# The second layer of a two-layer language-model tower: score products on 64 rows instead of 128, four key copies instead of eight

## The chip, the cores and the metric

The kernel runs on one core of a Trainium2 chip. The metric is the device time of one execution in microseconds (us), of which three were taken. A core has TensorE (PE; its weight loads are listed apart as PEld), VectorE (DVE), ScalarE (ACT), GpSimd (POOL) and SyncE (SP, which issues transfers). They run their own instruction streams and wait for each other through semaphores.

## The reference

16 sequences of 512 tokens, 128 values each, pass through an embedding and four blocks, each added to what it reads: h = h + block(layernorm(h)). The first two blocks (a recurrent network with a windowed attention, and a retrieval of expert rows) are the first layer and stay as they are. The last two are the second layer:

- The first attention ("a") has 8 heads of 64. Queries, keys and values are projections of the normed rows; queries and keys are turned by position (rope: x times a cosine plus the pairwise swapped x times a sine). Then softmax(q k / 8) v, and an output projection.
- The second attention ("f") has 8 heads of 16. Its input passes a convolution of three taps over the tokens; then queries, keys and values with a bias, scores, of each row's 512 scores only the 16 largest are kept, softmax over these, times v, and an output projection.

```python
attn = jnp.einsum('bhnd,bhmd->bhnm', q, k) * scale          # a: 8 heads of 64
logits = jnp.einsum('bmd,bpd->bmp', qd * scale, kd)         # f: 8 heads of 16
_, idx = lax.top_k(logits, TOPK)                            # 16 of 512
```

## The kernel before

`layer0` takes about 63% of the span and writes its result to a tensor in device memory. `layer1` then takes the 16 sequences one after the other. A sequence has 4 blocks of 128 query rows and 8 heads: 32 units of work for each attention. A unit is one head of one block: a score product of 128 query rows by 512 keys into one of three PSUM banks (`SC`), a softmax, four turns of 128 x 128 on PE (`AT`, `FT`), and four products with the values (`AO`, `FO`).

The order on each engine is written out by hand. `walk` goes through 32 steps per sequence, and at each step through a list of tasks of that engine, each with a lag. The two attentions are interleaved: step t works on unit t of "a" and, 42 steps behind (`UNITS + F_LAG`), on a unit of "f" of the sequence before. PE's order in a step is: the score product of "a" (`a_s`, L1398), the score product of "f" (`f_sc`, L1453), ends of blocks, a "piece", then AO (L1407), FO (L1464), the turns AT and FT (both L1421). Pieces are what prepares a sequence: normalisation, 16 projections with the rope factors (steps 12 to 27, L1354 on PE and `rotate`, L1631, on DVE), four value projections (L1363), and for "f" in steps 5, 7, 8 and 9 the turn of its input (L1372), the query projection (L1377), the key projection (L1381) and the value projection (L1386). All of these use one PSUM bank, `R`, so one waits for the one before to be read out.

DVE has the row maxima of "a" (L1661), the search for the 16 largest of "f" (two MAX8 with two MATCH_REPLACE8, L1667 to L1680), its mask (L1689), and the pieces. ACT has the two exponentials (L1531, L1547), the evictions of the turned weights (L1537, L1553) and pieces.

How the keys are padded. PE contracts over 128 rows (partitions). For "a", `q_t` holds two heads in the 128 rows of each of 4 slots. `k_t` has a slot for each of the 8 heads, filled in the 64 rows of that head and zero in the other 64: the product over 128 rows then takes only that head from `q_t`. The zeros are written once at the start by POOL (L1302). The keys of a pair of heads come out of `rotate` as two addends in `turned`; POOL adds them in `rope_adds` (L1323) twice, once for each half, into two slots. For "f" all 8 heads of 16 lie in the 128 rows of `q_f`; `f_k` (L1525) copies the projected keys eight times on ACT, each multiplied per row by a column of `head_rows`, which is one in the 16 rows of that head and zero elsewhere. `f_vals` on PE waits for all eight copies, as it overwrites `R`.

What follows a step in the code: `rope_added` counts POOL's adds, three per pair of heads, 12 per sequence; PE's first `a_s` of a sequence and DVE's `rotate` wait for it. `kf_ready` counts the copies.

Of the kernel before, what the change touches and what calls it, by code (L numbers as in the profile page):

```python
# [16 lines left out]
ALU = mybir.AluOpType  # L17
ACT = mybir.ActivationFunctionType
# [5 lines left out]
P = 128  # L24
B, T, D = 16, 512, 128
# [9 lines left out]
H = 8  # L35
# [9 lines left out]
CH = T // P  # L45
UNITS = CH * H
DH, HD = 64, 16
F_LAG = 10
ROPE_THETA = 10000.0
RSQRT_SEED = float(0x5F3759DF)  # L50


def wait_apart(eng, met, *waits):


    values = [v if isinstance(v, int) else eng.to_reg(v) for _, v in waits]
    eng.wait_ge(*met)
    for (sem, _), value in zip(waits, values):
        eng.wait_ge(sem, value)


class Steps:
# [18 lines left out]
    def wait(self):  # L81
        self.wait_lag(0)
# [984 lines left out]
def layer1(nc, d, hidden, out):  # L1067
# [5 lines left out]
    with ExitStack() as ctx:  # L1073
        def sb(name, shape, dt=F32):
            return ctx.enter_context(nc.sbuf_tensor(name, shape, dt))

        def pair(name, shape, dt=F32):
            return [sb(f"{name}_seq{j}", shape, dt) for j in range(2)]
# [16 lines left out]
        f_bv = sb("f_bv", [P, P])  # L1095
        f_wo = sb("f_wo", [P, P])
        f_bo = sb("f_bo", [P, P])
        head_rows = sb("head_rows", [P, H])
        f_bk = sb("f_bk", [P, H])
        h_a = pair("h_a", [P, CH, P])  # L1100
        u_a = sb("u_a", [P, CH, P])
        sq = sb("sq", [P, P])
# [7 lines left out]
        nt_f = sb("nt_f", [P, 3, CH])  # L1110
        xn_t = sb("xn_t", [P, T])
        q_t = pair("q_t", [P, 4, T])
        k_t = pair("k_t", [P, H, T])
        v_a = pair("v_a", [P, CH, T])
        turned = sb("turned", [P, 3, T])
        a_nmax = sb("a_nmax", [P, 2])
# [10 lines left out]
        x_c = sb("x_c", [P, T])  # L1127
        x_f = sb("x_f", [P, T])
        q_f = pair("q_f", [P, T])
        k_f = pair("k_f", [P, H, T])  # L1130
        v_f = pair("v_f", [P, CH, H, HD + 1])
        top_a = sb("top_a", [P, 2, TOP])
        top_b = sb("top_b", [P, 2, TOP])
# [21 lines left out]
        rope_added = sem("rope_added")  # L1155
# [4 lines left out]
        proj_used = sem("proj_used")  # L1160
# [20 lines left out]
        kf_ready = sem("kf_ready")  # L1181
# [24 lines left out]
        LOADS = 16 * (len(consts) + len(spread))  # L1206
# [21 lines left out]
        def walk(b, par, tasks, pieces, own=None):  # L1228
# [4 lines left out]
            for t in range(UNITS):  # L1233
                for task in tasks:
# [13 lines left out]
        def wait(eng, sem, value):  # L1248

            if not isinstance(value, int) or value > 0:  # L1250
                eng.wait_ge(sem, value)

        def score_bank(t, branch):
            return SC[(2 * t + (branch == "f")) % 3]

        def bank_before(b, x):

            c = x % 3
            while True:
# [36 lines left out]
        @block.gpsimd  # L1296
        def _(pool):
            pool.memset(u_t[:, :], 0.0).then_inc(cleared, 1)
            for v in v_f:
                pool.memset(v[:, :, :, :], 1.0).then_inc(cleared, 1)  # L1300
            for v in k_t:
                pool.memset(v[:, :, :], 0.0).then_inc(cleared, 1)  # L1302
            pool.wait_ge(cleared, 5)

            def residual_f(s, par):

                wait_apart(pool, (weights_in, LOADS), (h1_ready, CH * (s + 1)),
                           *(() if isinstance(s, int) and s < 2 else ((out_ready, CH * (s - 1)),)))
                pool.tensor_tensor(h_f[par][:, :, :], h1[:, :, :], f_bo[:, :].unsqueeze(1).to_broadcast([P, CH, P]), ALU.add
                                   ).then_inc(hf_ready, 1)  # L1310

            def rope_adds(s, par):

                for j in range(4):

                    wait_apart(pool, (weights_in, LOADS), (proj_used, 16 * s + 4 * j + 2),
                               *(((rope_added, 12 * s + 3 * j),) if j or not isinstance(s, int) or s else ()))
                    pool.tensor_tensor(q_t[par][:, j, :], q_t[par][:, j, :], turned[:, 0, :], ALU.add).then_inc(rope_added, 1)  # L1318
                    wait_apart(pool, (weights_in, LOADS), (proj_used, 16 * s + 4 * j + 4))
                    for e in range(2):  # L1320
                        half = slice(e * DH, (e + 1) * DH)
                        wait_apart(pool, (weights_in, LOADS), (rope_added, 12 * s + 3 * j + 1 + e))
                        pool.tensor_tensor(k_t[par][half, 2 * j + e, :], turned[half, 2, :], turned[half, 1, :], ALU.add  # L1323
                                           ).then_inc(rope_added, 1)

            def one(b, par):
                if there(b - 1):
                    residual_f(b - 1, 1 - par)
                if there(b + 1):
                    rope_adds(b + 1, 1 - par)  # L1330

            rope_adds(0, 0)
            rounds(pool, one)


        @block.tensor
        def _(pe):
# [43 lines left out]
                pe.matmul(R[:, :], f_wqkv[:, 1, :], x_f[:, :], start=True, stop=True).then_inc(f_proj, 1)  # L1381

            def f_vals(s, par):
                pe.wait_ge(kf_ready, H * (s + 1))
                for c in range(CH):
                    m = pe.matmul(R[:, c * P:(c + 1) * P], x_f[:, c * P:(c + 1) * P], f_wqkv[:, 2, :],  # L1386
                                  start=(c == 0), stop=True, skip_group_check=True)
                m.then_inc(f_vproj, 1)

            def a_s(s, u, par):  # L1390
                c, h = divmod(u, H)
                if u == 0:
                    pe.wait_ge(v_ready, CH * (s + 1))
                    pe.wait_ge(rope_added, 12 * (s + 1))
                before = bank_before(s, 2 * u)
                if before:
                    pe.wait_ge(*before)
                pe.matmul(score_bank(u, "a")[:, :], q_t[par][:, h // 2, c * P:(c + 1) * P], k_t[par][:, h, :],  # L1398
                          start=True, stop=True).then_inc(a_scores, 1)

            def a_v(s, u, par):
# [42 lines left out]
                m.then_inc(a_outed, 1)  # L1444

            def f_sc(s, u, par):
                c, h = divmod(u, H)
                if u == 0:
                    pe.wait_ge(qf_ready, s + 1)
                    pe.wait_ge(kf_ready, H * (s + 1))  # L1450
                t = (u + F_LAG) % UNITS
                pe.wait_ge(*bank_before(s + 1 + (u + F_LAG) // UNITS, 2 * t + 1))
                pe.matmul(score_bank(t, "f")[:, :], q_f[par][:, c * P:(c + 1) * P], k_f[par][:, h, :],  # L1453
                          start=True, stop=True).then_inc(f_scores, 1)

            def f_v(s, u, par):
                c, h = divmod(u, H)
# [3 lines left out]
                if h == 0:  # L1461
                    wait(pe, f_norm, CH * s + c)
                for j in range(CH):
                    m = pe.matmul(FO[:, h * (HD + 1):(h + 1) * (HD + 1)], f_pt[:, u % 2, j, :], v_f[par][:, j, h, :],  # L1464
                                  start=(h == 0 and j == 0), stop=(j == CH - 1), skip_group_check=True)
                m.then_inc(f_pv, 1)

            def f_turn(s, u, par):
# [27 lines left out]
        def _(act):  # L1496
# [68 lines left out]
            act.wait_ge(cleared, 5)  # L1565
            act.wait_ge(weights_ready, 1)
            for _, _, f in pre_a:
                f(0, 0)
# [4 lines left out]
        def _(dve):  # L1573
# [49 lines left out]
            def rotate(j, w):  # L1623

                def f(s, par):
                    dst = (q_t[par][:, j, :], turned[:, 0, :], turned[:, 2, :], turned[:, 1, :])[w]
                    dve.wait_ge(proj, 16 * s + 4 * j + w + 1)
                    if w:

                        wait(dve, rope_added, 12 * s + 3 * j - (2 if w == 1 else 0))  # L1630
# [104 lines left out]
            dve.wait_ge(cleared, 5)  # L1735
            for _, _, f in pre_a:
                f(0, 0)
            own.wait()
# [61 lines left out]
def shape_constants():  # L1800
# [5 lines left out]
    pe = np.zeros((T, D), np.float32)  # L1806
# [4 lines left out]
    half = slots // 2  # L1811
# [9 lines left out]
    for k, c in enumerate(CYCLES):  # L1821
# [23 lines left out]
```

## Time and profile before

| | |
|---|---|
| three runs | 8795.09, 8792.36, 8765.94 us; median 8792.36 us |
| the profiled execution, first to last instruction | 8782.5 us |
| PE busy | 7318.8 us, 83% |
| DVE busy | 6654.6 us, 76% |
| ACT busy | 3807.2 us, 43% |
| POOL busy | 4344.1 us, 49% |
| second layer begins | about 5518 us |

Busy time is what an engine spends in its instructions; PE's ends are modelled, so that instructions which follow one another closely overlap in the lists. A matmul of 32-bit numbers stands as two records for one product over 128 rows. PEclk is the TensorE clock that was granted, as a share of 2.4 GHz; 0.5 is its lower level of 1.2 GHz. In a row of waits, "A <- B" says that A's engine sat idle until B ended.

### The profile page before, as it was taken

To read this page: it belongs to the slowest core of one execution; us is meant where nothing else is said; L and a number is where in the kernel's file an instruction comes from. 1 tells how busy PE (TensorE), PEld (TensorE's weight loads), DVE (VectorE), ACT (ScalarE), POOL (GpSimd) and SP (SyncE) were. 2 spreads that over 40 slices of the span, in tenths; PEclk is the share of its full clock that TensorE was granted. 3 is DMA by queue.
4 is the path that set the end of the run, shared out by engine and by line. 5 is a ranking of instruction groups with operands and counts; after the bars stand their busy time and mean duration, and the time that the engine had idled before them with its cause. 6 is when DMAs were issued, how large, how long until landed. Compare 5 with 4: busy or idle time off the path is not lost. (4 is left out here: it accounts for less than half of the span.)

```text
span 8782.5 us, 150117 instructions
## 1 busy us (share of the span) xinstructions
PE 7318.8 (83%) x43392; PEld 6312.4 (72%) x43392; DVE 6654.6 (76%) x30393; ACT 3807.2 (43%) x11122; POOL 4344.1 (49%) x4445
## 2 busy tenths in 40 slices
PE   7888888788878878878778784689999999889997
PEld 7787787777777777777777774366666666666675
DVE  5777777777777777777777775377788878878888
ACT  3444444444444444444444442244444444444443
POOL 2777777777777777777777777200000000000000
PEclk7676776777777777777777776799999999999998
DMA  2333333333333333333333333000000000000000
GB/s 63 103 103 104 103 104 104 101 104 102 103 103 103 104 102 103 104 102 103 104 103 104 103 102 103 26 3 3 5 3 4 3 4 5 3 4 4 5 2 3
DMA packets 240514, 574.51 MB, mean 65 GB/s; under 512 B 71216, under 2 KB 106032, under 8 KB 239536
## 3 DMA queue, kind: packets, MB, share of 16 engines
q0 software_dynamic: 198656, 541.33, 21.4%
q1 hardware_dynamic: 41136, 25.90, 1.0%
q14 instruction: 555, 4.55, 0.2%
q8 instruction: 167, 2.74, 0.1%
HBM read 558.56 MB, written 8.39 MB: 65 GB/s over the span
## 5 line engine op out<-in xcount | busy, mean ns | idle before, releaser
L392 POOL DMA_INDIRECT rows<-experts_dram,idx_of x4096 | 3988.9, 974 | 1269.9 <-issue 1249.4
L546 PE MATMUL S<-rows,weights_diag_of 128*128 128x128 f32 x6144 | 1014.6, 342 | 322.6 <-ACT weights_diag_of L706 316.0
L942 DVE CUSTOM_DVE_ANT_0 rows<-rows,q_tok_of 128x128 f32<-128x128 f32 x4096 | 969.0, 286 | 364.3 <-DMA rows<-experts_dram,idx_of 363.9
L546 PEld LDWEIGHTS S<-rows,weights_diag_of 128*128 128x128 f32 x6144 | 986.0, 256 | 349.4 <-ACT weights_diag_of L706 315.7
L442 PEld LDWEIGHTS nr_bank<-h_t_of,w_hh 128*128 128x128 f32 x8192 | 1069.4, 209 | 217.9 <-DVE h_t_of L839 176.1
L442 PE MATMUL nr_bank<-h_t_of,w_hh 128*128 128x16 f32 x8192 | 1063.4, 272 | 149.1 <-DVE h_t_of L839 148.3
L706 ACT ACTIVATE weights_diag_of<-ident,val 128x128 f32<-128x128 f32 x3072 | 918.1, 389 | 30.3 <-DVE val L957 30.3
L1531 ACT ACTIVATE a_p<-SC,a_nmax 128x512 f32<-128x512 f32 x512 | 352.9, 689 | 1326.7 <-DVE a_nmax L1661 1326.7
L1318 POOL TENSOR_TENSOR q_t_seq<-q_t_seq,turned 128x512 f32<-128x512 f32 x64 | 80.9, 1264 | 1513.4 <-DVE turned L1631 1383.4
L1667 DVE MAX8 top_a<-SC 128x8 f32<-128x512 f32 x512 | 357.4, 698 | 470.9 <-PE SC L1453 454.7
L1407 PEld LDWEIGHTS AO<-v_a_seq,a_pt 128*128 128x128 f32 x4096 | 563.7, 203 | 198.3 <-issue 185.7
L442 PE MATMUL z_bank<-h_t_of,w_hh 128*128 128x16 f32 x4096 | 614.0, 284 | 0.0
L1464 PE MATMUL FO<-v_f_seq,f_pt 128*128 128x17 f32 x4096 | 568.4, 272 | 14.6 <-ACT f_pt L1553 14.6
L442 PEld LDWEIGHTS z_bank<-h_t_of,w_hh 128*128 128x128 f32 x4096 | 579.9, 218 | 0.0
L1464 PEld LDWEIGHTS FO<-v_f_seq,f_pt 128*128 128x128 f32 x4096 | 550.5, 208 | 39.6 <-ACT f_pt L1553 33.6
L1398 PE MATMUL SC<-k_t_seq,q_t_seq 128*128 128x512 f32 x1024 | 561.1, 632 | 11.8 <-issue 10.1
L637 ACT ACTIVATE tr<-r_in 128x64 f32<-128x64 f32 x512 | 131.8, 257 | 974.9 <-DVE r_in L820 974.9
L1407 PE MATMUL AO<-v_a_seq,a_pt 128*128 128x64 f32 x4096 | 547.9, 280 | 2.0 <-ACT a_pt L1537 2.0
L1453 PE MATMUL SC<-k_f_seq,q_f_seq 128*128 128x512 f32 x1024 | 547.3, 617 | 0.0
L1323 POOL TENSOR_TENSOR k_t_seq<-turned 64x512 f32<-64x512 f32 x128 | 161.4, 1261 | 579.2 <-DVE turned L1631 570.1
L1537 ACT COPY a_pt<-AT 128x512 f32<-128x512 f32 x512 | 300.4, 587 | 230.8 <-PE AT L1421 230.7
L1547 ACT ACTIVATE f_e<-SC,f_nmax 128x512 f32<-128x512 f32 x512 | 354.6, 693 | 100.6 <-DVEq L1678 98.5
(219 smaller groups left out, 14901.7 us busy)
## 6 DMA issues: line engine op xcount, KB each, us to landing
rows<-experts_dram,idx_of POOLq DMA_INDIRECT x4096
pe_rows<-pe_dram SPq DMA_DIRECT2D x64, 64.0 KB, 1.9
hidden<-h_of SPq DMA_DIRECT2D x64, 64.0 KB
h_a_seq<-hidden SPq DMA_DIRECT2D x16, 256.0 KB, 2.8
out<-f_out SPq DMA_DIRECT2D x16, 256.0 KB, 2.3
w_qkv<-qkv_dram SPq DMA_DIRECT2D x1, 1280.0 KB, 5.4
emb<-tok_w_dram,tile_ids POOLq DMA_INDIRECT x64, 2.5
rope<-rope_dram SPq DMA_DIRECT2D x1, 1024.0 KB, 7.9
```

Source lines behind the costliest of these rows:

```text
L392: pool.indirect_dma_start(out=rows[:, j, :], out_offset=None, in_=d["experts"], in_offset=bass.IndirectOffsetOnAxis(ap=idx[par][:, j:j + 1 ...
L442: m = pe.matmul(out[:, k * B:(k + 1) * B], w_hh[:, c:c + P], prev[:, k, :], start=(k == 0 and g != 0), stop=True, skip_group_check=True)
L546: m = pe.matmul(S[0][:, 0:P], weights_diag[g % 2][:, j, :], rows[:, g * GS + j, P:2 * P], start=(g == 0 and j == 0), stop=(g == UP_GROUPS ...
L706: nc.scalar.activation(weights_diag[g % 2][:, j % GS, :], ident[:, :], ACT.Copy, scale=val[:, j:j + 1]).then_inc(diag_ready, 1)
L942: own.mark(V.tensor_tensor_reduce(row, row, q_tok[par][:, :], 1.0, 0.0, ALU.mult, ALU.add, xd[:, g * GS + j:g * GS + j + 1]))
L1398: pe.matmul(score_bank(u, "a")[:, :], q_t[par][:, h // 2, c * P:(c + 1) * P], k_t[par][:, h, :], start=True, stop=True).then_inc(a_scores, 1)
L1407: m = pe.matmul(AO[:, h * DH:(h + 1) * DH], a_pt[:, u % 2, j, :], v_a[par][:, j, h * DH:(h + 1) * DH], start=(h == 0 and j == 0), stop=(j ...
L1453: pe.matmul(score_bank(t, "f")[:, :], q_f[par][:, c * P:(c + 1) * P], k_f[par][:, h, :], start=True, stop=True).then_inc(f_scores, 1)
L1464: m = pe.matmul(FO[:, h * (HD + 1):(h + 1) * (HD + 1)], f_pt[:, u % 2, j, :], v_f[par][:, j, h, :], start=(h == 0 and j == 0), stop=(j == ...
L1531: nc.scalar.activation(a_p[:, u % 2, :], score_bank(u, "a")[:, :], ACT.Exp, bias=a_nmax[:, u % 2:u % 2 + 1], accum_out=a_sum[:, u:u + 1]). ...
L1547: nc.scalar.activation(f_e[:, u % 2, :], score_bank((u + F_LAG) % UNITS, "f")[:, :], ACT.Exp, bias=f_nmax[:, u % 2:u % 2 + 1]).then_inc(f_ ...
L1667: own.mark(V.max(top_a[:, u % 2, :], score_bank((u + F_LAG) % UNITS, "f")[:, :]))
```

## The change

The keys of "a" are no longer padded: `k_t` has 4 slots of two heads, like `q_t`, and the product is taken over the 64 rows of its head in both. POOL adds the key addends of a pair in one instruction over 128 rows, so `rope_added` counts 8 per sequence; the memset of `k_t` goes. For "f" there are four copies of the keys instead of eight (`PARTS`): copy e keeps the rows of head e and of head e + 4, which lie in different halves of the rows, and the product is taken over the 64 rows of the half in which its head lies. The heads of "f" are taken in the order 0, 4, 1, 5, 2, 6, 3, 7 so that the half changes from unit to unit as it does in "a": the two products of a step use the same half.

```diff
+F_HEADS = (0, 4, 1, 5, 2, 6, 3, 7)
+PARTS = 4
-        k_t = pair("k_t", [P, H, T])
+        k_t = pair("k_t", [P, 4, T])
-        k_f = pair("k_f", [P, H, T])
+        k_f = pair("k_f", [P, PARTS, T])
-            for v in k_t:
-                pool.memset(v[:, :, :], 0.0).then_inc(cleared, 1)
-            pool.wait_ge(cleared, 5)
+            pool.wait_ge(cleared, 3)
...
                     pool.tensor_tensor(q_t[par][:, j, :], q_t[par][:, j, :], turned[:, 0, :], ALU.add).then_inc(rope_added, 1)
-                    wait_apart(pool, (weights_in, LOADS), (proj_used, 16 * s + 4 * j + 4))
-                    for e in range(2):
-                        half = slice(e * DH, (e + 1) * DH)
-                        wait_apart(pool, (weights_in, LOADS), (rope_added, 12 * s + 3 * j + 1 + e))
-                        pool.tensor_tensor(k_t[par][half, 2 * j + e, :], turned[half, 2, :], turned[half, 1, :], ALU.add
-                                           ).then_inc(rope_added, 1)
+                    wait_apart(pool, (weights_in, LOADS), (proj_used, 16 * s + 4 * j + 4),
+                               (rope_added, 8 * s + 2 * j + 1))
+                    pool.tensor_tensor(k_t[par][:, j, :], turned[:, 2, :], turned[:, 1, :], ALU.add
+                                       ).then_inc(rope_added, 1)
...
-                pe.matmul(score_bank(u, "a")[:, :], q_t[par][:, h // 2, c * P:(c + 1) * P], k_t[par][:, h, :],
+                half = slice(h % 2 * DH, (h % 2 + 1) * DH)
+                pe.matmul(score_bank(u, "a")[:, :], q_t[par][half, h // 2, c * P:(c + 1) * P], k_t[par][half, h // 2, :],
                           start=True, stop=True).then_inc(a_scores, 1)
...
-                c, h = divmod(u, H)
+                c, n = divmod(u, H)
+                h = F_HEADS[n]
+                half = slice(h // PARTS * DH, (h // PARTS + 1) * DH)
...
-                pe.matmul(score_bank(t, "f")[:, :], q_f[par][:, c * P:(c + 1) * P], k_f[par][:, h, :],
+                pe.matmul(score_bank(t, "f")[:, :], q_f[par][half, c * P:(c + 1) * P], k_f[par][half, h % PARTS, :],
                           start=True, stop=True).then_inc(f_scores, 1)
...
-                for h in range(H):
-                    nc.scalar.activation(k_f[par][:, h, :], R[:, :], ACT.Identity, scale=head_rows[:, h:h + 1],
-                                         bias=f_bk[:, h:h + 1]).then_inc(kf_ready, 1)
+                for e in range(PARTS):
+                    nc.scalar.activation(k_f[par][:, e, :], R[:, :], ACT.Identity, scale=head_rows[:, e:e + 1],
+                                         bias=f_bk[:, e:e + 1]).then_inc(kf_ready, 1)
...
-        "head_rows": (head[:, None] == np.arange(H)).astype(np.float32),
+        "head_rows": (head[:, None] % PARTS == np.arange(PARTS)).astype(np.float32),
```

The other lines follow: `head_rows` and `f_bk` have 4 columns, the waits on `rope_added`, `kf_ready` and `cleared` have the new counts, and `f_v` takes the values of the head in the new order.

## Rows read from the trace of the kernel before

**Rows 1.** The page: the span in 40 slices, busy tenths.

```profile
PE   7888888788878878878778784689999999889997
POOL 2777777777777777777777777200000000000000
```

**Rows 2.** Windows: length, busy time of each engine (instructions), PEclk, DMA share, GB/s.

```profile
200.00:5600.00 5400.00, 4275.69 (x26348) 4036.24 (x26347) 4045.33 (x23614) 2270.69 (x7883) 4044.20 (x4194) 0.73 0.35 102
7000.00:7200.00 200.00, 182.67 (x1034) 135.73 (x1034) 160.10 (x404) 94.66 (x196) 16.73 (x13) 0.93 0.01 4
```

**Rows 3.** The chain of waits, one smooth step: start, us, what.

```profile
7001.75 0.86 PE SC L1398 x2
7002.61 0.86 PE SC L1453 x2
7003.47 0.86 PE R L1354 x2
7004.32 0.84 PE AO L1407 x8
7005.16 0.85 PE FO L1464 x8
7006.02 0.48 PE AT L1421 x4
7006.50 0.44 PE FT L1421 x4
```

**Rows 4.** Waits of DVE in the second layer: total us, times, longest.

```profile
DVE top_a L1667 <- PE SC L1453: 454.7, 352, 5.3
```

**Rows 5.** Waits of PE in the second layer: total us, times, longest.

```profile
PE R L1386 <- ACT k_f_seq L1525: 76.5, 16, 5.7
```

**Rows 6.** Timeline around two waits for the key copies: start, us, what [idle before].

```profile
6912.06 5.46 ACT L1525 ACTIVATE k_f_seq<-R,f_bk,head_rows 128x512 f32<-128x512 f32 x8
6917.56 2.07 PE L1386 MATMUL R<-f_wqkv,x_f 128*128 128x128 f32 x8 [4.93 <-ACT k_f_seq L1525]
6927.18 0.60 PE L1436 MATMUL AT<-ident,a_o 128*128 128x128 f32 x4
...
8642.33 1.16 PE L1386 MATMUL R<-f_wqkv,x_f 128*128 128x128 f32 x8 [3.76 <-ACT k_f_seq L1525]
8643.33 1.67 PE L1464 MATMUL FO<-v_f_seq,f_pt 128*128 128x17 f32 x8
```

**Rows 7.** Windows of PE alone around 6917: length, busy, PEclk, DMA.

```profile
6918.00:6920.00 2.00, 2.00 (x12) 0.50 0.03 8
6926.00:6928.00 2.00, 2.00 (x11) 0.88 0.00 0
```

**Rows 8.** Timeline of PE behind waits of about two us.

```profile
6254.98 2.07 PE L1398 MATMUL SC<-k_t_seq,q_t_seq 128*128 128x512 f32 x2 [2.10 <-issue]
7047.16 1.12 PE L1398 MATMUL SC<-k_t_seq,q_t_seq 128*128 128x512 f32 x2 [1.99 <-issue]
5723.76 1.12 PE L1377 MATMUL R<-x_f,f_wqkv 128*128 128x512 f32 x2 [2.55 <-DVE x_f L1650]
5724.72 1.55 PE L1407 MATMUL AO<-v_a_seq,a_pt 128*128 128x64 f32 x8
```

**Rows 9.** Groups of POOL in the second layer: count, busy, mean ns, idle before.

```profile
L1323 POOL TENSOR_TENSOR k_t_seq<-turned 64x512 f32<-64x512 f32 x120 | 151.3, 1261 | 560.9 <-DVE turned L1631 552.3
L1318 POOL TENSOR_TENSOR q_t_seq<-q_t_seq,turned 128x512 f32<-128x512 f32 x60 | 75.8, 1264 | 1480.1 <-DVE turned L1631 1350.2 <-issue 129.9
```

**Rows 10.** Timeline at the start of the second layer.

```profile
5519.99 6.97 POOL L1302 MEMSET k_t_seq<- 128x4096 f32 x2
5530.24 1.55 DVE L1730 TENSOR_SCALAR w_qkv<-w_qkv,gamma 128x2560 f32<-128x2560 f32 x1 [13.68 <-DMA f_bo<-f_bo_dram]
```

**Rows 11.** Line L1398: duration ns min/median/max; timeline of the product behind 7047.16.

```profile
L1398 PE MATMUL SC<-k_t_seq,q_t_seq x1024: 592/595/1220, 5602.1 to 8587.0; 128*128 128x512 f32 x171
7048.12 1.02 PE L1453 MATMUL SC<-k_f_seq,q_f_seq 128*128 128x512 f32 x2
```

More of the change, by code:

```diff
@@ L1097, in layer1 @@
         f_bo = sb("f_bo", [P, P])
-        head_rows = sb("head_rows", [P, H])
-        f_bk = sb("f_bk", [P, H])
+        head_rows = sb("head_rows", [P, PARTS])
+        f_bk = sb("f_bk", [P, PARTS])
         h_a = pair("h_a", [P, CH, P])
@@ L1316, in rope_adds @@
                     wait_apart(pool, (weights_in, LOADS), (proj_used, 16 * s + 4 * j + 2),
-                               *(((rope_added, 12 * s + 3 * j),) if j or not isinstance(s, int) or s else ()))
+                               *(((rope_added, 8 * s + 2 * j),) if j or not isinstance(s, int) or s else ()))
                     pool.tensor_tensor(q_t[par][:, j, :], q_t[par][:, j, :], turned[:, 0, :], ALU.add).then_inc(rope_added, 1)
-                    wait_apart(pool, (weights_in, LOADS), (proj_used, 16 * s + 4 * j + 4))
-                    for e in range(2):
-                        half = slice(e * DH, (e + 1) * DH)
-                        wait_apart(pool, (weights_in, LOADS), (rope_added, 12 * s + 3 * j + 1 + e))
-                        pool.tensor_tensor(k_t[par][half, 2 * j + e, :], turned[half, 2, :], turned[half, 1, :], ALU.add
-                                           ).then_inc(rope_added, 1)
+                    wait_apart(pool, (weights_in, LOADS), (proj_used, 16 * s + 4 * j + 4),
+                               (rope_added, 8 * s + 2 * j + 1))
+                    pool.tensor_tensor(k_t[par][:, j, :], turned[:, 2, :], turned[:, 1, :], ALU.add
+                                       ).then_inc(rope_added, 1)
             def one(b, par):
@@ L1383, in f_vals @@
             def f_vals(s, par):
-                pe.wait_ge(kf_ready, H * (s + 1))
+                pe.wait_ge(kf_ready, PARTS * (s + 1))
                 for c in range(CH):
@@ L1393, in a_s @@
                     pe.wait_ge(v_ready, CH * (s + 1))
-                    pe.wait_ge(rope_added, 12 * (s + 1))
+                    pe.wait_ge(rope_added, 8 * (s + 1))
                 before = bank_before(s, 2 * u)
@@ L1446, in f_sc @@
             def f_sc(s, u, par):
-                c, h = divmod(u, H)
+                c, n = divmod(u, H)
+                h = F_HEADS[n]
+                half = slice(h // PARTS * DH, (h // PARTS + 1) * DH)
                 if u == 0:
                     pe.wait_ge(qf_ready, s + 1)
-                    pe.wait_ge(kf_ready, H * (s + 1))
+                    pe.wait_ge(kf_ready, PARTS * (s + 1))
                 t = (u + F_LAG) % UNITS
                 pe.wait_ge(*bank_before(s + 1 + (u + F_LAG) // UNITS, 2 * t + 1))
-                pe.matmul(score_bank(t, "f")[:, :], q_f[par][:, c * P:(c + 1) * P], k_f[par][:, h, :],
+                pe.matmul(score_bank(t, "f")[:, :], q_f[par][half, c * P:(c + 1) * P], k_f[par][half, h % PARTS, :],
                           start=True, stop=True).then_inc(f_scores, 1)
             def f_v(s, u, par):
-                c, h = divmod(u, H)
+                c, n = divmod(u, H)
+                h = F_HEADS[n]
                 if u == 0:
@@ L1460, in f_v @@
                 pe.wait_ge(f_t_ready, UNITS * s + u + 1)
-                if h == 0:
+                if n == 0:
                     wait(pe, f_norm, CH * s + c)
@@ L1464, in f_v @@
                     m = pe.matmul(FO[:, h * (HD + 1):(h + 1) * (HD + 1)], f_pt[:, u % 2, j, :], v_f[par][:, j, h, :],
-                                  start=(h == 0 and j == 0), stop=(j == CH - 1), skip_group_check=True)
+                                  start=(n == 0 and j == 0), stop=(j == CH - 1), skip_group_check=True)
                 m.then_inc(f_pv, 1)
@@ L1564, in _ @@
             nc.scalar.preload_act_table_set("exp_and_others")
-            act.wait_ge(cleared, 5)
+            act.wait_ge(cleared, 3)
             act.wait_ge(weights_ready, 1)
@@ L1628, in f @@
                     if w:
-                        wait(dve, rope_added, 12 * s + 3 * j - (2 if w == 1 else 0))
+                        wait(dve, rope_added, 8 * s + 2 * j - (1 if w == 1 else 0))
                     V.tensor_tensor(dst, R[:, :], rope[:, w, :], ALU.mult).then_inc(proj_used, 1)
@@ L1734, in _ @@
             dve.sem_inc(weights_ready, 1)
-            dve.wait_ge(cleared, 5)
+            dve.wait_ge(cleared, 3)
             for _, _, f in pre_a:
```

## The prediction

> **What bounds the kernel now.** I read the page's slices first. They fall into two parts: up to the 25th GpSimd (POOL) gathers rows, and behind it POOL is idle and TensorE (PE) stands at 9 [rows 1]. The change touches only this second layer, from about 5520 us on. The table of windows gives its pace: of 200 us PE is busy 183, VectorE (DVE) 160, ScalarE (ACT) 95, POOL 17, at a granted clock of 0.93 [rows 2]. The chain of waits shows why: in a smooth step it holds PE alone, piece behind piece, with no other engine between: two score products of 0.86 us (SC), a projection (R), values (AO, FO), turns (AT, FT), 5.2 us in all [rows 3]. What DVE waits for says the same from the other side: 352 of the 512 steps begin with DVE idle until PE's second score product, and in the other 160 it does not wait there [rows 4]. So an added PE microsecond lengthens about 352 steps; in the rest DVE or another wait covers it.
>
> PE itself stops in a few places per sequence. The list of its waits puts the largest on ACT: before the value projection of the second attention (L1386) it waits for `k_f`, 16 times, 76.5 us in total [rows 5]. The timeline shows one: ACT writes the eight copies in 5.46 us, PE sits 4.93 us and then restarts [rows 6]. The windows show what follows: the granted clock is 0.50 (1.2 of 2.4 GHz) behind the restart and full again only inside 6926 to 6928 [rows 7].
>
> **The change part by part.**
>
> *k_f: four activations, not eight.* One takes 5.46/8 = 0.683 us, so four end 2.73 us earlier, and the wait of 4.93 us becomes 2.2 us. Behind it stand values and turns on PE that ACT's evictions must feed; these stand behind `k_f` in ACT's order and come 2.73 us earlier too, and DVE, which then waits for the next score product, has room. 16 x 2.73 = 44 us. Then the clock. From the restart at 6917.56 to the end of the second score product at 6927.18 the step took 9.62 us [rows 6]; its pieces at full clock take 0.88 (eight records at a quarter of the 0.44 us that the four of an FT group take) + 0.84 + 0.85 + 0.48 + 0.44 + 0.86 + 0.86 = 5.21 us [rows 3]. The half clock so costs 4.41 us. Of the 16 waits 15 restart like this one; the last, 3.76 us long, restarts with 1.16 us for the eight and falls to the lower level just behind them: its FO group takes 1.67 us [rows 6], where a smooth one takes 0.85. Would 2.2 us keep the clock? Five waits of some two us stand before L1398 at the loop's turn: four go on at full clock like the one at 7047.16 (two records in 1.12 us), one at half (2.07); a sixth, of 2.55 us before L1377, restarts at full clock and is at half in the AO group behind (1.55 us) [rows 8]. I take 4 in 6: 0.67 x 16 x 4.41 = 47 us. Together 91 us gained; between 44 (clock lost as now) and 44 + 71 = 115 (never lost).
>
> *One key rope add, not two.* POOL loses 64 of the 1.26 us adds, 81 us; an add of 64 partitions costs what one of 128 does [rows 9]. They stand before nothing that PE waits for: POOL spends 552 us waiting for DVE ahead of these adds, and none of the rows of PE's waits names POOL. The reuse of `turned` is four steps away, some 20 us. Value 0; between 0 and, were the cover gone, a few us at the first sequence, where the loop has no steps to hide it. *The memset of the keys goes*: 6.97 us on POOL, which end at 5526.96, while DVE starts the layer at 5530.23, released by the last constant [rows 10]. Value 0. Smaller constants, the order of the heads and the new semaphore counts issue nothing more: 0.
>
> *Score products on 64 rows.* Each still streams 512 columns, so I keep 0.86 us; both products of a step lie in the same half, so nothing of one can run beside the other. A gain in streaming is excluded by that. What is new is that PE goes from 128 rows to 64 and back in every step, twice per step. No product of the trace has fewer than 128 rows, so I bound a switch. From below: PE changes what it does at each AT group, and that group takes 0.48 us where the FT group behind it takes 0.44 [rows 3]; a change of kind costs 0.04 us, and a switch could cost nothing. From above: the array empties before the new shape enters and the weights are loaded into the empty array. A score record lasts 0.592 us while the next starts 0.43 us after it, so emptying shows 0.165 us [rows 11]; behind an idle array the second product starts 0.96 us after the first (7048.12 behind 7047.16) [rows 8, 11], against 0.86 us in the smooth step [rows 3], so a load that nothing hides is 0.10 us. Together 0.27 us. Which row is nearest? The restart of an empty array, as half of the array's rows have to become a unit of their own; I take emptying in full and half of the load, 0.22 us, and keep 0 and 0.27 for the range. 2 x 0.22 x 352 = 155 us lost (0 to 190). In the 160 other steps the extra lies under DVE's work.
>
> The Trainium skill, "TensorEngine Tiling (Array Packing)", section Tiling Modes, states that changing the tiling mode, unlike changing the tile, drains TensorE. No run here shows it yet. By it the sum goes to its upper price, 190 - 91 = 99 us slower; without any drain it is the 91 us gained of the first rival.
>
> *Sum.* 155 - 91 = 64 us slower. The profiled span is 8782.5 us; the median of the three runs, 8792.36, lies 9.9 us above, and the runs spread over 29 us. 8782.5 + 64 + 9.9 = 8856 us.
>
> **The rivals.**
>
> *A switch is free, and the shorter k_f is all that remains.* For it: PE has hidden every weight load in the smooth step so far, and its changes of kind cost 0.04 us. Against: none of those changes the number of rows. 8792 - 91 = 8701 us, faster. It decides from a switch below 0.09 us (704 x 0.09 = 63; 91 - 63 = 28).
>
> *The two cancel.* A switch of 0.09 to 0.165 us, the exposed load alone or the emptying alone: 704 x 0.13 = 92 against 91, 8793 us, no measurable change. For it: one of the two prices may be hidden while the other isn't.
>
> *The clock.* The smooth stretch runs at 0.93; the first layer, with narrow products and waits, at 0.73 [rows 2]. If PE were granted that little with half-row products, 352 steps of 5.2 us would take 27% longer, +494 us, about 9290 us. Against: nothing is idle that was busy; the trace neither shows nor excludes it.
>
> *The change does not do what it says:* the wait before L1386 stays because ACT starts `k_f` behind other work. It starts at 6912.06 after the squares, and nothing in the change moves that; but with only the switch left the time is 8792 + 155 = 8947 us. I find little for it.
>
> **How the numbers follow.** A difference below 0.3%, 26 us, can't be told from none here. Forecast (a switch above 0.165 us): 0.42, by itself 8815 to 8940. Free switch: 0.34. Cancel: 0.17. Clock: 0.04. Wait unchanged: 0.03. Faster 0.34, same 0.17, slower 0.42 + 0.04 + 0.03 = 0.49. The range has to hold the free switch and the dear one: downwards 8792 - 115 = 8677, of which I leave the last 13 us out, so 8690; upwards 190 - 44 = 146, 8938, and some microseconds for steps that DVE covers today, so 8950.
>
> **What would show it.** In the profile after, the wait of L1386 on `k_f` should be about 2.2 us, 16 times, and the clock behind it mostly 1.00. In a smooth step the chain should show the piece before the first score product and the one behind the second longer by about 0.2 us each, at 0.86 for the products, and DVE's wait for SC longer by 0.4 us. ACT should fall by 44 us and POOL by 81 us. If the step stays at 5.2 us, the price of the switch was wrong and the kernel is faster; if the pieces all grow alike and the clock of rows 2 falls, it is the clock.

## The result, and the profile after

The changed kernel takes 9370.12 us (median of four runs, 9354.15 to 9380.48) against 8784.01 us of the kernel before in the same runs. The ratio is 1.0663, with a 95% interval of 1.0641 to 1.0685: 586 us slower. The forecast was 8856 us within 8690 to 8950. The direction was right, the size was not, and the rival that comes near it, the clock at about 9290 us, had been given a chance of 0.04.

The page of the changed kernel shows it in two rows. The first 24 slices are much as before. Behind them PE stands at 9 throughout, and the granted clock is at 7 and 8 and at the end at 5.

```profile
PE   7888888888888888888888749999999999999999
...
PEclk7677776777777677777777658887878787787755
```

In the kernel before, the clock was near full in this part:

```profile
PEclk7676776777777777777777776799999999999998
```

Windows over the second layer of the kernel after (length, busy us of PE, PEld, DVE, ACT and POOL with their instructions, PEclk, DMA share, GB/s; the second and third answer to [rows 2]):

```profile
5600.00:9377.00 3777.00, 3706.49 (x16216) 2511.08 (x16214) 2514.53 (x6311) 1458.91 (x2981) 176.70 (x136) 0.76 0.01 3
7000.00:7200.00 200.00, 195.15 (x883) 133.72 (x883) 137.94 (x354) 80.44 (x166) 9.18 (x7) 0.78 0.01 4
9000.00:9200.00 200.00, 196.64 (x624) 134.59 (x624) 102.82 (x254) 55.47 (x104) 1.59 (x1) 0.50 0.00 1
```

The same window of the kernel before:

```profile
5600.00:8782.00 3182.00, 2896.52 (x16214) 2136.09 (x16212) 2515.53 (x6311) 1477.84 (x3044) 252.41 (x196) 0.93 0.01 4
```

A mean clock of 0.93 over 3182 us is 2 x 0.07 x 3182 = 445 us at the lower level; 0.76 over 3777 us is 1813 us. Work at the lower level takes twice as long, so about half of this is lost on PE: some 223 us before and 906 after, 684 more. That is more than the 595 us by which the second window is longer, because PE also stands idle less, 71 us (3777 - 3706) instead of 285 (3182 - 2897). By these windows, an estimate as PE's ends are modelled, 595 = 684 (clock) - 214 (waits that went) + 125 (the rest, the switches of rows below among it). DVE's busy time is unchanged, ACT's is down 19 us over these windows and POOL's 76 us: the engines that lost work are not the ones that count.

A smooth step at full clock stands in the chain of waits of the kernel after (start, us, what), which answers to [rows 3]:

```profile
7607.52 1.05 PE SC L1397 x2
7608.57 0.86 PE SC L1454 x2
7609.43 1.05 PE R L1352 x2
7610.49 0.84 PE AO L1406 x8
7611.32 0.85 PE FO L1466 x8
7612.18 0.48 PE AT L1420 x4
7612.66 0.44 PE FT L1420 x4
```

The chain gives a piece from the end of the one before, so what a switch costs stands in the piece behind it. The first score product has 0.19 us more than the 0.86 of [rows 3], the second has none, the piece behind it 0.19 again; the rest of the step is to the hundredth as before. 5.58 us from one first product to the next (7613.10), 5.19 before. So a switch of rows costs 0.19 us each way, where 0.22 was put.

What PE and DVE waited for in the second layer of the kernel after (total us, times, longest; answering to [rows 4, 5]):

```profile
PE R L1370 <- DVEq L1644: 37.6, 11, 3.8
DVE top_a L1669 <- PE SC L1454: 1072.7, 453, 7.4
```

The wait for `k_f`, 76.5 us in [rows 5], is in the list no more, and L1370 is the largest that is left of PE's, apart from one wait at the start of the layer. DVE now waits for PE in 453 steps and more than twice as long as in [rows 4]. PE is at work nearly all the time, at half speed for about half of it.

Where does the clock go? The timeline of PE in the kernel after, around its wait at 7077 (start, us, what, idle before), and windows of PE alone (length, busy, PEclk, DMA):

```profile
7077.24 0.33 PE L1476 MATMUL FT<-ident,f_o 128*128 128x128 f32 x1 [0.49 <-DVE f_o L1713]
7081.41 1.11 PE L1370 MATMUL R<-ident,u_f 128*128 128x128 f32 x4 [3.85 <-DVEq L1644]
7087.47 2.07 PE L1397 MATMUL SC<-k_t_seq,q_t_seq 64*128 64x512 f32 x2
7165.15 1.92 PE L1352 MATMUL R<-xn_t,w_qkv 128*128 128x512 f32 x2
```

```profile
7078.00:7080.00 2.00, 0.00 (x0) 0.94 0.02 4
7084.00:7086.00 2.00, 2.00 (x11) 0.50 0.00 0
7120.00:7122.00 2.00, 2.00 (x3) 0.50 0.00 0
7160.00:7162.00 2.00, 2.00 (x7) 0.50 0.00 0
7168.00:7170.00 2.00, 2.00 (x18) 0.87 0.04 8
```

The kernel before has the same wait before the same instruction (there L1372), and its windows show a fall there too:

```profile
7079.02 1.12 PE L1372 MATMUL R<-ident,u_f 128*128 128x128 f32 x4 [3.84 <-DVEq L1642]
7084.94 1.91 PE L1398 MATMUL SC<-k_t_seq,q_t_seq 128*128 128x512 f32 x2
7086.65 1.16 PE L1453 MATMUL SC<-k_f_seq,q_f_seq 128*128 128x512 f32 x2
```

```profile
7076.00:7078.00 2.00, 0.00 (x0) 0.67 0.02 4
7084.00:7086.00 2.00, 2.00 (x8) 0.50 0.00 0
7086.00:7088.00 2.00, 2.00 (x8) 0.77 0.00 0
7088.00:7090.00 2.00, 2.00 (x21) 1.00 0.00 0
```

Before, the clock is back 10 us after it fell (from 7076.7 to 7086.9, by the shares of the windows), in the first pair of score products behind the wait. After the change it is down from 7079.8 to 7168.5, 89 us, with PE busy without a gap from 7081 on; eight pairs of score products pass before it comes back, in the second step that has one of the 16 projections (L1352, steps 12 to 27). The clock falls at a wait, as it did before; what is new is that the work behind the wait doesn't bring it back for several steps. It is not only the lack of a projection: three of these steps hold one of "f" over 128 rows (L1375, L1379, L1384). Of the 13 falls of 68 us or more ahead of the last, six end in the second step with L1352, and seven already behind step 11's output projection of "a" and the turns at L1342. The last fall begins at 8889 and lasts to the end, 490 us; the last sequence's "f" has no projections beside it, and from 9136 on no products of "a" either.

### The profile page after: what moved, and what is told of

It is laid out like the page before. It is cut to its first block and busy times, and to the rows that moved or that the text cites. A ratio compares the mean times of both kernels' runs of the same rounds, so it can differ in the third digit from the quotient of the medians.

```text
span 9377.1 us, 149751 instructions
## 1 busy us (share of the span) xinstructions
PE 8172.2 (87%) x43392; PEld 6740.1 (72%) x43392; DVE 6658.0 (71%) x30393; ACT 3789.8 (40%) x11058; POOL 4257.5 (45%) x4379
## 5 line engine op out<-in xcount | busy, mean ns | idle before, releaser
L548 PE MATMUL S<-rows,weights_diag_of 128*128 128x128 f32 x6144 | 1038.8, 348 | 329.0 <-ACT weights_diag_of L708 323.6
L548 PEld LDWEIGHTS S<-rows,weights_diag_of 128*128 128x128 f32 x6144 | 1011.0, 262 | 357.8 <-ACT weights_diag_of L708 326.7
L708 ACT ACTIVATE weights_diag_of<-ident,val 128x128 f32<-128x128 f32 x3072 | 918.1, 389 | 30.3 <-DVE val L959 30.3
L1406 PEld LDWEIGHTS AO<-v_a_seq,a_pt 128*128 128x128 f32 x4096 | 669.8, 238 | 257.7 <-issue 253.9
L1397 PE MATMUL SC<-k_t_seq,q_t_seq 64*128 64x512 f32 x1024 | 723.5, 795 | 11.8 <-issue 11.2
L1454 PE MATMUL SC<-k_f_seq,q_f_seq 64*128 64x512 f32 x1024 | 696.2, 768 | 0.0
L1466 PEld LDWEIGHTS FO<-v_f_seq,f_pt 128*128 128x128 f32 x4096 | 657.8, 243 | 42.9 <-issue 39.7
L1466 PE MATMUL FO<-v_f_seq,f_pt 128*128 128x17 f32 x4096 | 674.0, 300 | 2.0 <-ACT f_pt L1555 2.0
L1406 PE MATMUL AO<-v_a_seq,a_pt 128*128 128x64 f32 x4096 | 658.4, 317 | 0.0
L1454 PEld LDWEIGHTS SC<-k_f_seq,q_f_seq 64*128 64x128 f32 x1024 | 239.0, 238 | 321.0 <-issue 312.4
L1309 POOL TENSOR_TENSOR h_f_seq<-h_mid,f_bo 128x512 f32<-128x512 f32 x16 | 25.2, 1577 | 959.3 <-DVE h_mid L1706 918.8
```

The source lines that it names most:

```text
L548: m = pe.matmul(S[0][:, 0:P], weights_diag[g % 2][:, j, :], rows[:, g * GS + j, P:2 * P], start=(g == 0 and j == 0), stop=(g == UP_GROUPS ...
L708: nc.scalar.activation(weights_diag[g % 2][:, j % GS, :], ident[:, :], ACT.Copy, scale=val[:, j:j + 1]).then_inc(diag_ready, 1)
L1397: pe.matmul(score_bank(u, "a")[:, :], q_t[par][half, h // 2, c * P:(c + 1) * P], k_t[par][half, h // 2, :], start=True, stop=True).then_in ...
L1406: m = pe.matmul(AO[:, h * DH:(h + 1) * DH], a_pt[:, u % 2, j, :], v_a[par][:, j, h * DH:(h + 1) * DH], start=(h == 0 and j == 0), stop=(j ...
L1454: pe.matmul(score_bank(t, "f")[:, :], q_f[par][half, c * P:(c + 1) * P], k_f[par][half, h % PARTS, :], start=True, stop=True).then_inc(f_s ...
```

## The experiments

Two kinds of cause stood against each other: that half-row products keep the clock down (called "rows" below), or that the waits and copies which the change removes, or the short gaps at the switches, do it. Each expectation below was written before its run.

**The removed work alone: both products over 128 rows again.**

```diff
-                pe.matmul(score_bank(u, "a")[:, :], q_t[par][half, h // 2, c * P:(c + 1) * P], k_t[par][half, h // 2, :],
+                pe.matmul(score_bank(u, "a")[:, :], q_t[par][:, h // 2, c * P:(c + 1) * P], k_t[par][:, h // 2, :],
...
-                pe.matmul(score_bank(t, "f")[:, :], q_f[par][half, c * P:(c + 1) * P], k_f[par][half, h % PARTS, :],
+                pe.matmul(score_bank(t, "f")[:, :], q_f[par][:, c * P:(c + 1) * P], k_f[par][:, h % PARTS, :],
```

> The changed kernel with both score products over all 128 rows again; four key copies and one key add as changed. Each score product then sums two heads, so what it computes differs; its instructions and sizes are those of the kernel before. Theory (the rows bring the clock down, the removed work is a gain): the granted clock of the second layer as before, 0.93 or better, a smooth step 5.2 us, the wait for k_f 2.2 us instead of 4.9, time 8784 - 91 = 8693 us (8669 to 8740). Rival (the removed waits and copies, not the rows, let the clock fall): clock 0.78, about 9300 us.

Measured: 8726.01 us, ratio 0.9931 (0.9914 to 0.9948), so 58 us gained; clock 0.93. The removed work is a gain and hardly touches the clock. Nor do the zeros in the padded keys show: the keys here have fewer zero rows than those of the kernel before, which stood at 0.93 too. One row of PE's waits in this run, and the timeline behind one of them:

```profile
PE R L1384 <- ACT k_f_seq L1527: 32.7, 15, 3.0
```

```profile
7092.68 1.16 PE L1384 MATMUL R<-f_wqkv,x_f 128*128 128x128 f32 x8 [2.26 <-ACT k_f_seq L1527]
7094.76 1.83 PE L1466 MATMUL FO<-v_f_seq,f_pt 128*128 128x17 f32 x8
```

The wait fell by 76.5 - 32.7 = 44 us, the 44 that were predicted. The half clock behind it did not go: PE restarts at full clock (1.16 us for the eight) and is at the lower level one to two microseconds later (FO at 1.83 us). Of the 14 such waits of 2.2 to 3.0 us, 12 went this way and two kept the clock.

**The rows alone, everything else as before.**

```diff
-                pe.matmul(score_bank(u, "a")[:, :], q_t[par][:, h // 2, c * P:(c + 1) * P], k_t[par][:, h, :],
+                half = slice(h % 2 * DH, (h % 2 + 1) * DH)
+                pe.matmul(score_bank(u, "a")[:, :], q_t[par][half, h // 2, c * P:(c + 1) * P], k_t[par][half, h, :],
...
-                pe.matmul(score_bank(t, "f")[:, :], q_f[par][:, c * P:(c + 1) * P], k_f[par][:, h, :],
+                half = slice(h // 4 * DH, (h // 4 + 1) * DH)
+                pe.matmul(score_bank(t, "f")[:, :], q_f[par][half, c * P:(c + 1) * P], k_f[par][half, h, :],
```

> The kernel before (padded keys, eight copies, two adds, the memset) with only the rows changed: both score products on the 64 rows of the head's half, the heads of f in the changed order. Theory (rows): the clock falls to about 0.78 in the second layer as in the changed kernel, time 9370 us or up to 91 us more. Rival (the removed copies and waits): only the two switches per step are left, 8784 + 155 = 8940 us at a clock of 0.93.

Measured: 9375.31 us, ratio 1.0673 (1.0641 to 1.0705), clock 0.76 over the second layer: the changed kernel's time. The whole loss is in the rows, and the copies saved are worth nothing that shows once PE is this slow: with all eight copies PE waited for `k_f` only twice here, 3.6 us in all.

**One more product per step, over 128 rows or over 64.** Both kernels add a product of the same 512 columns into the same bank ahead of the 64-row product of "a", which overwrites it. They differ only in the rows of the added one.

```diff
+                pe.matmul(score_bank(u, "a")[:, :], q_t[par][:, h // 2, c * P:(c + 1) * P], k_t[par][:, h // 2, :],
+                          start=True, stop=True)
                 pe.matmul(score_bank(u, "a")[:, :], q_t[par][half, h // 2, c * P:(c + 1) * P], k_t[par][half, h // 2, :],
```

> The changed kernel with one more product per unit of a: the same product over all 128 rows into the same bank, ahead of the one on 64 rows that overwrites it. PE gets 512 x 0.86 = 440 us more at full clock, and as many switches as in the changed kernel. Theory (half-row products bring the clock down, full-row ones hold it): clock above 0.9 in the second layer, 8784 + 64 + 440 = 9290 us, less than the changed kernel's 9370 although it does more. Rival (the short gaps at the switches bring it down): a product more per step makes the gaps a smaller share, here and in its twin with a second half-row product alike, both some 9290 us.

```diff
+                pe.matmul(score_bank(u, "a")[:, :], q_t[par][half, h // 2, c * P:(c + 1) * P], k_t[par][half, h // 2, :],
+                          start=True, stop=True)
                 pe.matmul(score_bank(u, "a")[:, :], q_t[par][half, h // 2, c * P:(c + 1) * P], k_t[par][half, h // 2, :],
```

> The twin: the added product is the same 64-row product once more, same columns, same number of switches. Theory (rows): the clock stays as low as in the changed kernel, 0.5 in the steps without a projection, and the added product costs 440 / 0.78 = 560 us: 9370 + 560 = 9930 us or more. Rival (gaps): as its twin, 9290 us at a clock above 0.9.

Measured: 9322.88 us with the full one (1.0613, 1.0591 to 1.0636), 9871.23 us with the half one (1.1238, 1.1185 to 1.1291), near the 9290 and somewhat below the 9930 that the theory of rows gave. The windows from 5600 to 8600, first of the kernel with the full product, then of its twin:

```profile
5600.00:8600.00 3000.00, 2891.80 (x14116) 1823.09 (x14116) 2012.58 (x5085) 1180.18 (x2466) 159.38 (x123) 0.94 0.01 3
```

```profile
5600.00:8600.00 3000.00, 2961.86 (x12532) 1902.58 (x12533) 1785.17 (x4518) 1055.63 (x2188) 139.93 (x108) 0.81 0.01 3
```

Both add the same number of products of the same shape but for the rows, and both have the two switches per step; the clock is 0.94 and 0.81 (0.79 in the same window of the changed kernel). A kernel that does 512 products more than the changed one is 47 us faster than it, because they are full ones. The gaps at the switches are excluded as the cause: both kernels have as many.

**Half rows for "a" alone.**

```diff
-                pe.matmul(score_bank(u, "a")[:, :], q_t[par][:, h // 2, c * P:(c + 1) * P], k_t[par][:, h, :],
+                half = slice(h % 2 * DH, (h % 2 + 1) * DH)
+                pe.matmul(score_bank(u, "a")[:, :], q_t[par][half, h // 2, c * P:(c + 1) * P], k_t[par][half, h, :],
```

> The kernel before with the 64-row product for a alone; f stays on 128 rows with its padded keys. As many switches as in the changed kernel. Theory (rows, by their share of the products): the clock falls in part of the steps without a projection or not at all; between 8784 + 155 = 8940 and 9370 us. Rival (one switch pair per step is enough to bring the clock down): as the changed kernel, 9370 us or more.

Measured: 9067.00 us, 1.0310 (1.0283 to 1.0336), clock 0.88, inside the range of the theory of rows and 300 us below its rival's. Over the 3456 us of this window the clock costs 0.12 x 3456 = 415 us, some 190 more than before and 490 less than in the changed kernel, with as many switches. One full product of the two keeps most of the clock.

**A full product only in the steps without a projection, at two places.** First between the two half ones:

```diff
+                if t < 12 or (isinstance(s, int) and s == B - 1):
+                    pe.matmul(score_bank(t, "f")[:, :], q_f[par][:, c * P:(c + 1) * P], k_f[par][:, h % PARTS, :],
+                              start=True, stop=True)
                 pe.matmul(score_bank(t, "f")[:, :], q_f[par][half, c * P:(c + 1) * P], k_f[par][half, h % PARTS, :],
```

> The changed kernel with a 128-row product more, into the bank that the 64-row product of f then overwrites, only in the steps that have no projection (12 of 32, and the last sequence). It adds some 205 products of 0.86 us, 176 us at full clock. Theory (the clock falls because these steps hold too few 128-row products): clock 0.9 or more throughout, 8784 + 64 + 176 = 9024 us, faster than the changed kernel. Rival (the clock falls for another reason): 9370 + 176 = 9546 us or more.

Measured: 9627.18 us, 1.0947 (1.0913 to 1.0981), clock 0.77 over the second layer, above even the rival's 9546. The theory missed: the full product did not bring the clock back there. It stood between the two half ones, so PE changed rows four times in the step, and no two full-row pieces met at it. So about as many (224 against 212) were put in front of both, right behind the turns:

```diff
+                if u < 12:
+                    pe.matmul(score_bank(u, "a")[:, :], q_t[par][:, h // 2, c * P:(c + 1) * P], k_t[par][:, h // 2, :],
+                              start=True, stop=True)
                 pe.matmul(score_bank(u, "a")[:, :], q_t[par][half, h // 2, c * P:(c + 1) * P], k_t[par][half, h // 2, :],
```

(and, as before, ahead of the product of "f" in the last sequence, where there is no "a").

> The changed kernel with a 128-row product more in the 12 steps without a projection (and in the last sequence's steps of f alone), now ahead of both 64-row products, right behind the turns, so that PE changes rows twice in the step as in the changed kernel; the earlier run had it between the two and so four changes. It adds some 200 products, 172 us at full clock. Theory (a fallen clock comes back in a step in which the 128-row work lies in one piece, turns and one full product; the earlier place broke it up): clock 0.9 or more, 8784 + 64 + 172 = 9020 us. Rival (one full product per step is too little wherever it stands, and the kernel with a full product in every step kept its clock only because it also had projections): as the earlier run, 9627 us.

Measured: 9100.54 us, 1.0365 (1.0337 to 1.0393), near the theory's 9020 and far from its rival's 9627: faster than the changed kernel by 270 us with 224 products more, and faster than the kernel with such products in the other place by 527 us. The whole second layer, first of the kernel with the product in between, then of the one with it in front:

```profile
5600.00:9608.00 4008.00, 3952.22 (x16632) 2486.82 (x16632) 2513.98 (x6311) 1454.71 (x2979) 176.67 (x136) 0.77 0.01 3
```

```profile
5600.00:9114.00 3514.00, 3384.81 (x16672) 2208.89 (x16670) 2513.42 (x6313) 1443.04 (x2983) 178.71 (x138) 0.90 0.01 3
```

The clock is back for the most part, not wholly: 0.10 x 3514 = 351 us are still lost, against 223 before and 906 in the changed kernel.

**The two products in different halves.**

```diff
-F_HEADS = (0, 4, 1, 5, 2, 6, 3, 7)
+F_HEADS = (4, 0, 5, 1, 6, 2, 7, 3)
```

> The changed kernel with the heads of f in the order 4, 0, 5, 1, 6, 2, 7, 3: the two products of a step lie in different halves of the rows. Theory (two halves can work side by side): the pair, 1.72 us at full clock before, takes 0.9 to 1.3 us, and the second layer loses up to 440 us at full clock; the clock as low as in the changed kernel or lower, since less is streamed: 8950 to 9300 us. Rival (products follow one another in any halves): 9370 us within 30 us.

Measured: 8650.44 us, 0.9836 (0.9811 to 0.9862): faster than both kernels by one line, and below the range that either theory gave. The timeline and the chain of this kernel show the two products side by side, each with its records starting within 0.01 us of the other's:

```profile
7102.91 0.69 PE L1397 MATMUL SC<-k_t_seq,q_t_seq 64*128 64x512 f32 x1
7102.91 0.69 PE L1454 MATMUL SC<-k_f_seq,q_f_seq 64*128 64x512 f32 x1
7103.44 0.59 PE L1397 MATMUL SC<-k_t_seq,q_t_seq 64*128 64x512 f32 x1
7103.45 0.59 PE L1454 MATMUL SC<-k_f_seq,q_f_seq 64*128 64x512 f32 x1
```

```profile
7102.98 0.62 PE SC L1397
7103.60 0.01 PE SC L1454
7103.61 0.42 PE SC L1397
7104.03 0.01 PE SC L1454
7104.04 1.09 PE AT L1442 x8
```

The pair takes 1.06 us with the switch into it, 1.91 in the changed kernel and 1.72 before. The expectation had the pair right and the clock wrong: it is 0.88, not 0.76 or less. Behind the falls of this run at 7001, 7018, 7035, 7196 and 7213 it was back after 7 to 10 us, at or just behind a pair of score products, much as in the kernel before. Where there are pairs, both halves at once do for the clock what products over 128 rows do. Where there are none they can't: when "a" has ended and the product of "f" on 64 rows is left alone, the clock is at the lower level to the end, while the same part of the kernel before (8590 to 8782) stands at 0.78:

```profile
5600.00:8420.00 2820.00, 2593.50 (x15581) 1861.69 (x15582) 2352.71 (x5938) 1385.04 (x2887) 175.31 (x135) 0.91 0.01 4
8420.00:8639.00 219.00, 209.40 (x638) 132.71 (x638) 153.03 (x374) 58.37 (x96) 1.59 (x1) 0.50 0.01 3
```

From the last product of "a" to the end this kernel takes 231 us and the kernel before 195, so something may be left to gain there; no run tried it. DVE waits for PE in only 294 steps here:

```profile
DVE top_a L1669 <- PE SC L1454: 313.9, 294, 4.4
```

**The wait for k_f by itself, at 128 rows.** From the kernel before; ACT makes one plain copy, and POOL the eight masked ones:

```diff
-                for h in range(H):
-                    nc.scalar.activation(k_f[par][:, h, :], R[:, :], ACT.Identity, scale=head_rows[:, h:h + 1],
-                                         bias=f_bk[:, h:h + 1]).then_inc(kf_ready, 1)
+                wait(act, kf_ready, H * s)
+                nc.scalar.copy(k_raw[:, :], R[:, :]).then_inc(kr_ready, 1)
...
+                wait_apart(pool, (weights_ready, 1), (kr_ready, s + 1))
+                for h in range(H):
+                    pool.tensor_scalar(k_f[par][:, h, :], k_raw[:, :], head_rows[:, h:h + 1], f_bk[:, h:h + 1],
+                                       ALU.mult, ALU.add).then_inc(kf_ready, 1)
```

> The kernel before with 128-row products and padded keys; ACT takes one plain copy of the projected keys out of PSUM, and POOL, idle there, makes the eight masked copies from it; the value projection waits for the plain copy alone, the first score products of f for their own head's copy. Theory (the wait for k_f and the half clock behind it are worth 44 to 115 us): the wait of L1386's successor falls from 4.9 to under 1 us, 16 x 4.2 = 67 us, and the clock behind it holds, up to 71 us more: 8784 - 138 = 8646 us (8646 to 8717). Rival (POOL's copies, 8 x 1.3 us, are late for the first score products of f and a new wait takes the place): 8784 us, nothing gained.

Measured: 8713.34 us, 0.9913 (0.9893 to 0.9933), 83 us gained, inside the range and well short of 138. Two rows of PE's waits in this run:

```profile
PE R L1396 <- ACT k_raw L1536: 0.5, 1, 0.5
PE AT L1431 <- ACT a_ot L1551: 45.1, 32, 4.1
```

The wait for the copies is gone (0.5 us); another, for the turned output of "a", grew from 15.8 us before to 45.1. The clock of the second layer is 0.94 instead of 0.93.

**Both together.** The different halves, and POOL's copies, four of them.

> The kernel with the two products of a step in different halves, which took 8650 us, and besides POOL makes its four masked key copies from one plain copy by ACT. Theory (the two gains lie at different places: the pair of products in every step, the wait for k_f once per sequence): the 36 us of that wait go, and some half clock behind it, as that alone brought 0.87% to the kernel before: 8650 - 36 to 76 = 8574 to 8614 us. Rival (DVE, whose waits for PE are already down to 314 us, sets the pace where the wait was): 8630 to 8650 us.

Measured: 8663.70 us, 0.9864 (0.9847 to 0.9880), beside 0.9836 (0.9811 to 0.9862) without POOL's copies: no gain on top. The gain that was expected is not there, as the rival said; its reason, that DVE sets the pace, is not shown. In this run PE waits 5.6 us for the plain copy and 30.3 us for the turned output of "a" (10.6 without POOL's copies), and the clock is 0.86 instead of 0.88, so part of the 36 us that were taken away came back as other waits, and some may have gone with the clock. The best version measured is the one line.

## Why the prediction was wrong

- **k_f: four activations.** The wait went from 4.9 to 2.26 us and 44 us went, as worked out. The clock behind it was mis-sized: 47 us were put for it (kept in 4 of 6 cases), and the run without half rows shows 58 - 44 = 14 (kept in 2 of 14). The rows it was read from, [rows 8], were mostly waits ahead of score products; here the wait stands ahead of the value projection and AO and FO, and the clock falls behind the restart, as the sixth of those rows, of another kind, had already shown. That what stands behind the wait decides is not shown by a run. The 91 us of this part were 58 (46 to 76) with full rows, and nothing with half rows, where PE was too slow to wait for the copies.
- **The key adds and the memset: nothing.** As said. POOL lost 76 us in the second layer, and none of it shows in the time; the run with the rows alone, which keeps them, takes as long as the changed kernel.
- **The switch of rows.** Taken at 0.22 us, measured at 0.19 both ways, in every step of the chain. The emptying alone, 0.165 us in [rows 11], is nearer to this than emptying and a whole exposed load, 0.27. How many steps pay it in time is not settled: 0.38 us make 134 us in the 352 steps of the forecast and 195 in all 512, DVE now waits for PE in 453, and the balance over the windows above leaves 125. The Trainium skill, "TensorEngine Tiling (Array Packing)", section Tiling Modes, states that a change of tiling mode drains TensorE. The rows of the smooth step agree with it as far as they go: 0.19 us at each change of rows, and none at the second product, which keeps the rows.
- **The clock is the step that failed.** The sum has no term for it: it stood among the rivals at a chance of 0.04, on the ground that nothing is idle that was busy. In its place the runs show a clock of 0.76 instead of 0.93, some 684 us more lost on PE, with the rows alone as its cause. The ground looked for what makes the clock fall and not for what brings it back. The trace before held the clue: [rows 7] show the clock back within the second score product, and of the 50 falls behind 5670 us that end before the kernel does, 42 end within a score product. Those were the products about to be changed. The rival's price, 9290 us, was near by some luck: it took the 0.73 of the first layer, which has other work, and 352 of the 512 steps; the second layer came to 0.76.
- **The direction was right partly by luck.** Slower was forecast from the switches, less the copies saved; most of the loss came from the clock, for which nothing was put.
- **Why both products in one half mattered.** The prediction took from it only that nothing runs side by side. It is what costs the clock too: side by side, the pair takes 1.06 us and the clock is back after a fall about as soon as in the kernel before.

What stays open: why a full product between two half ones doesn't bring the clock back and one behind the turns mostly does. The two runs show that the place counts; they don't part the four switches from the neighbours of the product. Nor is the place all: in the last 32 steps, where both kernels run the same order, the clock is at 0.67 and 0.61, against 0.78 in the last 32 steps of the kernel before.

## What to carry to other kernels

A product may do more for a kernel than its result: it may be what brings the clock back after a wait. Look in the windows at which instructions the granted clock rises, and be wary of an edit to those. Two half-row products of a step belong in different halves, where they ran side by side here (1.06 us for the pair against 1.91) and the clock returned much as with full ones; in one half they cost two switches of 0.19 us and bought nothing. Saving work ahead of a wait is worth nothing once the waiting engine is too slow to wait: the change without half rows gained 58 us, and with half rows the kernels with four and with eight copies take the same time.

## What the runs showed of the hardware

- Granted clock: with both 512-column products over 64 rows of one half, the lower level (1.2 GHz) held for 89 us, 87 of them gapless PE work; with the same over 128 rows, or over both halves at once, it held for 7 to 10 us in the falls shown above. With the product of "f" alone over 64 rows it held for the last 220 us of the kernel with different halves.
- A product more per step raised the clock from 0.79 to 0.94 when it was over 128 rows, and from 0.79 to 0.81 when it was over 64 (windows to 8600).
- The clock can fall behind a wait as well as in it: after waits of 2.2 to 3.0 us, most of 2.26, it fell in 12 of 14 cases, and PE had by then run on at full clock for 0.8 to 1.9 us.
- The Trainium skill, "TensorE: Matmul & The Clock Gate", section Part 3 on packing small matmuls, states that tiles in different row groups run concurrently, with starts about 4 ns apart. The records of the pair above start 0 to 0.01 us apart, which agrees; the pair takes 1.06 us with the switch into it, and one half-row product with its switch 1.05 us in the changed kernel.
